# Moving work at the seams of a fused attention and mixture-of-experts kernel

### What is the reference?

```python
def _L0_attn_ref(x, W_qkv, b_qkv, W_out, b_out):   # H = 16 heads of 32
    q, k, v = heads(x @ W_qkv + b_qkv)
    q_prime, k_prime = relu(q), relu(k)
    kv_cos = einsum('bhld,bhle->bhde', k_prime * cos_w, v)      # kv_sin with sin_w
    context = einsum(q_cos, kv_cos) + einsum(q_sin, kv_sin)
    norm = einsum('bhld,bhd->bhl', q_cos, k_cos.sum(2)) + einsum(q_sin, k_sin.sum(2))
    return (context / (norm[..., None] + EPS)) @ W_out + b_out

def _L0_ffn_ref(x, choice_w, w1, w2):
    probs = softmax(einsum('bsd,ed->bse', x, choice_w))
    G, I = top_k(swapaxes(probs, -1, -2), S * 2 // E)
    x_in = take_along_axis(x[:, None], I[..., None], axis=2)
    x_mlp = einsum('bekf,efd->bekd', silu(einsum('bekd,edf->bekf', x_in, w1)), w2)
    return zeros_like(x).at[b_idx, I].add(G[..., None] * x_mlp)

xn = layernorm(x)
return x + _L0_attn_ref(xn, ...) + _L0_ffn_ref(xn, ...)
```

### Which lines change?

Six things are moved or left out.

- GpSimd splits the output weights in blocks 1 and 2 of the first batch, in four portions, two copies or subtractions each, and no longer in the first block; ScalarE waits for them from block 4 on.
- The search keeps a candidate in which the bit is already set, and takes it away with one operation where too few were counted; `hit` becomes a word of PSUM, `miss`. In the first steps the search stands behind the division, two bits are settled in step 3, and TensorE takes the counts at other places of steps 2 to 4. In step 0, half a projection of q now stands ahead of the transposed probabilities.
- The first expert's list is made in the last projection block of the second batch.
- Of the norm of the second batch's first block, the first half's four passes over the rows are made in steps 8, 10, 12 and 14 of the context stage.
- Weights, rows and gains for a ninth expert are neither loaded nor split nor gathered; the loops of SyncE and GpSimd take 7 turns, and GpSimd's last expert stands behind its loop. ScalarE waits for the scatter of the expert before at its semaphore, not at one that GpSimd passes on.
- The subtraction that splits the transposed output stands behind the division in steps 1 and 2 on VectorE, and ahead of it from step 3 on, as before.

```diff
@@ gpsimd
-            pool.wait_ge(w_in[O], 16)
-            for k in range(KD):
-                nc.gpsimd.tensor_copy(wo_hi[:, k, :], raw_weights(O)[:, k, :]).then_inc(wo_hi_ready, 1)
-            for k in range(KD):
-                pool.wait_ge(wo_hi_ready, k + 1)
-                nc.gpsimd.tensor_tensor(wo_lo[:, k, :], raw_weights(O)[:, k, :], wo_hi[:, k, :].bitcast(F32), ALU.subtract
-                                        ).then_inc(wo_ready, 1)
+            def out_weights(c, half):
+
+                for k in (2 * half, 2 * half + 1):
+                    if c == 1:
+                        pool.wait_ge(w_in[O], 16)
+                        nc.gpsimd.tensor_copy(wo_hi[:, k, :], raw_weights(O)[:, k, :]).then_inc(wo_hi_ready, 1)
+                    elif c == 2:
+                        pool.wait_ge(wo_hi_ready, k + 1)
+                        nc.gpsimd.tensor_tensor(wo_lo[:, k, :], raw_weights(O)[:, k, :], wo_hi[:, k, :].bitcast(F32),
+                                                ALU.subtract).then_inc(wo_ready, 1)
...
                     base_copy(c)
+                    if b == 0:
+                        out_weights(c, 0)
                     pool.wait_ge(k_read, AHEAD + (b * NBLK + c) * TPB + 3)
                     base_bias(c)
+                    if b == 0:
+                        out_weights(c, 1)
...
-                    pool.wait_ge(rows_turned, (e * UNITS + u + 1) * TPB)
-                    apart(pool)
-                    gather((u + 1) % UNITS)
+                    if u < UNITS - 1 or not last:
+                        pool.wait_ge(rows_turned, (e * UNITS + u + 1) * TPB)
+                        apart(pool)
+                        gather((u + 1) % UNITS)
...
+            with pool.Fori(0, E - 1) as e:
+                expert(e, False)
+            expert(E - 1, True)
@@ sync
+            def store_normed(j, s, made=None):
+                sp.wait_ge(xn_ready, j * TPB + (2 * s + 2 if made is None else made))
...
                 if b < B - 1:
-                    store_normed(n + NBLK, 0)
-                    next_x(n + NBLK + 1, 0)
-                    store_normed(n + NBLK, 1)
+                    store_normed(n + NBLK, 1, 2)
...
                 if b < B - 1:
+                    store_normed(n + NBLK, 0, TPB)
+                    next_x(n + NBLK + 1, 0)
@@ scalar
                 first_block(b * NBLK)
-                act.wait_ge(wo_ready, KD)
-                with act.Fori(1, NBLK - 1) as i:
+                if b == 0:
+                    with act.Fori(1, NBLK // 2) as i:
+                        block(i)
+                    act.wait_ge(wo_ready, KD)
+                with act.Fori(NBLK // 2 if b == 0 else 1, NBLK - 1) as i:
                     block(i)
...
-                    if u == 0:
-                        act.wait_ge(expert_added, AHEAD + e)
-                    else:
+                    if u == 0 and e > 0:
+                        act.wait_ge(added[B - 1], e * (16 * SLOT_TILES))
+                    elif u > 0:
...
-                        rows_hi(n + 1, tt)
+                        if n + 1 < E * UNITS:
+                            rows_hi(n + 1, tt)
...
-                        if u == UNITS - 1:
+                        if u == UNITS - 1 and e < E - 1:
@@ vector
+            def norm_turned(s, tt, turn):
+
+                dve.wait_ge(tr_done, turn * TPB - 2 + 2 * s)
+                nc.vector.tensor_scalar(
+                    xn[:, 2 * s + tt, :].rearrange("p (k i j) -> p i k j", k=KD, i=HPG),
+                    x_half[s][:, tt, :].rearrange("p (i k j) -> p i k j", k=KD, i=HPG), mv[:, s, tt, 0:1],
+                    rstd[:, s, tt:tt + 1], ALU.subtract, ALU.mult).then_inc(xp_ready, 1)
+
+            def norm_tile_store(s, tt):
+                src = x_half[s]
+                nc.vector.tensor_scalar(src[:, tt, :], src[:, tt, :], mv[:, s, tt, 0:1], rstd[:, s, tt:tt + 1],
+                                        ALU.subtract, ALU.mult).then_inc(xn_ready, 1)
...
+            def first_marks(c):
+
+                if c == 0:
+                    dve.wait_ge(xn_stored[0], 16 * B * NBLK)
+                    dve.wait_ge(pieces_turned, B * (NBLK - 2) * TPB)
                     list_head(0, 0, 0, first_hi, first_pay)
-                elif t in (3, 5, 7, 9):
-                    list_part(0, 0, 0, (t - 3) // 2, first_lo[:, (t - 3) // 2, :, :])
+                list_part(0, 0, 0, c, first_lo[:, c, :, :])
...
                 if b < B - 1:
-                    norm_half(n_last + 1, 0, 2, False)
+                    norm_half(n_last + 1, 0, None, False)
+                else:
+                    for c in range(3):
+                        first_marks(c)
...
+                    if b == B - 1:
+                        if t == 0:
+                            first_marks(3)
+                        elif t == 1:
+                            list_tail(0, 0, None, 7)
+                        elif t == 2:
+                            list_rows(0, 0, 7)
...
                     if b < B - 1 and t == 2:
-                        norm_store(0)
                         norm_store(1)
...
                 def count(s):
 
-                    me.did(nc.vector.tensor_tensor(cand[:, :], thr[:, :], bit[:, s:s + 1], ALU.bitwise_or))
-                    me.wait()
                     nc.vector.tensor_scalar(mark, probT, cand[:, :].bitcast(F32), None, ALU.is_ge, ALU.add,
                                             accum_out=cnt[:, 0:1]).then_inc(route_dve, 1)
 
                 def settle(s):
 
                     dve.wait_ge(route_pe, b * ROUTE + s + 2)
-                    me.did(nc.vector.tensor_scalar(hit[:, :], ps[:, 7, 0:1], float(CAP) - 0.5,
-                                                   bit[:, NT + s:NT + s + 1].bitcast(F32), ALU.is_ge, ALU.mult))
+                    me.did(nc.vector.tensor_scalar(miss, ps[:, 7, 0:1], float(CAP) - 0.5,
+                                                   bit[:, NT + s:NT + s + 1].bitcast(F32), ALU.is_lt, ALU.mult))
                     me.wait()
-                    me.did(nc.vector.tensor_tensor(thr[:, :], thr[:, :], hit[:, :], ALU.bitwise_or))
+                    if s < BITS - 1:
+                        me.did(nc.vector.scalar_tensor_tensor(cand[:, :], miss, bit[:, s + 1:s + 2], cand[:, :],
+                                                              ALU.bitwise_or, ALU.bitwise_xor))
+                    else:
+                        me.did(nc.vector.tensor_tensor(thr[:, :], miss, cand[:, :], ALU.bitwise_xor))
                     me.wait()
...
                 def step(t, ring):
                     par = ring % 2
-                    if t >= 2:
-                        search(t)
+                    if t == 3:
+                        next_bit(2)
+                    elif 3 < t <= BITS:
+                        next_bit(t)
...
-                    if t < 2:
-                        search(t)
-                    if t >= 1 and not (t > NT):
-                        dve.wait_ge(oT_hi_ready, b * NT + t)
-                        nc.vector.tensor_tensor(oT_lo[:, 1 - par, :], ps[:, 6, :], oT_hi[:, 1 - par, :].bitcast(F32),
-                                                ALU.subtract).then_inc(oT_ready, 1)
+                    if 3 <= t <= NT:
+                        turned_out_lo(t - 1, 1 - par)
...
                         nc.vector.tensor_tensor(o4, o4, r4, ALU.mult).then_inc(o_ready, 1)
+                    if 1 <= t <= 2:
+                        turned_out_lo(t - 1, 1 - par)
+                    if t == 0:
+                        search_start()
+                    elif t == 1:
+                        count(0)
+                    elif t == 2:
+                        next_bit(1)
+                    elif t == 3:
+                        next_bit(3)
...
+                    if b < B - 1 and t in (8, 10):
+                        norm_turned(0, t // 2 - 4, 2)
+                    elif b < B - 1 and t in (12, 14):
+                        norm_tile_store(0, t // 2 - 6)
                     if b == B - 1:
-                        first_marks(t)
                         first_unit(t)
@@ tensor
+                    if b == B - 1:
+                        if t == 1:
+                            first_list()
+                        elif t == 2:
+                            spread(0, 7)
...
+                def counted(k):
+                    exchange(k)
+                    nc.tensor.matmul(ps[:, 7, 0:1], same_block, cnt[:, 0:1], start=True, stop=True).then_inc(route_pe, 1)
...
                     if t == 0:
+                        q_half(2, 4, 1)
                         exchange(0)
                         for h in range(2):
                             last = nc.tensor.transpose(ps[:, 7, h * P:(h + 1) * P], probE[:, h * P:(h + 1) * P], ident)
                         last.then_inc(route_pe, 1)
-                        q_half(2, 4, 1)
-                    if 1 <= t <= BITS:
-                        exchange(t)
```

(94 more changed lines are left out.)

### Where does the old version spend its time?

One profiled execution on the slowest core, in us unless ns is written; L12 is line 12 of the kernel. 1 busy time (PEld: TensorE's weight loads), 2 busy tenths in 40 slices (PEclk: granted clock), 3 DMA queues, 4 the chain that ended last, 5 costly groups with the idle time before them and its releaser, 6 DMA issues.

```text
span 2409.6 us, 34867 instructions
## 1 busy us (share of the span) xinstructions
PE 2364.5 (98%) x12586; PEld 2006.1 (83%) x12586; DVE 1401.0 (58%) x2730; ACT 839.1 (35%) x1470; POOL 1106.8 (46%) x980
## 2 busy tenths in 40 slices
PE   7999999999999999999999999999999999999997
PEld 6899978888999888888888888888888888888886
DVE  7777788967776888643543543543543544444433
ACT  4455444444454445322322322322223223223222
POOL 2000024400000246666566665665665665765765
PEclk9999999999999999999999999999999999999998
DMA  7555433445453434622522522522523423423322
GB/s 189 168 120 157 121 61 53 56 95 161 121 146 99 76 55 70 152 51 45 121 48 46 119 47 45 120 45 48 120 44 53 116 44 64 104 46 72 94 44 44
DMA packets 128139, 209.66 MB, mean 87 GB/s; under 512 B 28728, under 2 KB 53944, under 8 KB 127808
## 3 DMA queue, kind: packets, MB, share of 16 engines
q0 software_dynamic: 57728, 119.09, 27.6%
q1 hardware_dynamic: 70336, 89.68, 12.9%
HBM read 124.54 MB, written 100.93 MB: 94 GB/s over the span
## 4 chain that ended last, share of the span: by engine, by line
PE 93%; DVE 5%; ACT 1%; issue 1%; DMA 1%; POOL 0%; SPq 0%; DVEq 0%; ACTq 0%; POOLq 0%
PE ps L1291 30%; PE ps L1292 29%; PE ps L1293 29%; PE ps L1387 2%; PE ps L1519 1%; PE ps L1318 1%; DVE work L1229 0%; DVE thr L1141 0%; DVE stats L785 0%; DVE work L1212 0%; DMA xo<-in_L_attn_x_dram 0%; DMA normed_rows<-xo 0%; DVE qT L1004 0%; PE ps L1505 0%; DVE xT_lo L846 0%
## 5 line engine op out<-in xcount | busy, mean ns | idle before, releaser
L449 POOL DMA_INDIRECT rows<-normed_rows,idx_row x528 | 563.7, 1068 | 209.0 <-issue 209.0
L1291 PE MATMUL ps<-xi_hi,w_hi 128*128 128x512 f32 x1024 | 404.3, 395 | 0.0
L1291 PE MATMUL ps<-w_hi,h_hi 128*128 128x512 f32 x1024 | 402.3, 393 | 0.0
L1292 PE MATMUL ps<-xi_lo,w_hi 128*128 128x512 f32 x1024 | 400.4, 391 | 0.0
L1292 PE MATMUL ps<-w_lo,h_hi 128*128 128x512 f32 x1024 | 399.4, 390 | 0.0
L1293 PE MATMUL ps<-w_hi,h_lo 128*128 128x512 f32 x1024 | 399.1, 390 | 0.0
L1293 PE MATMUL ps<-xi_hi,w_lo 128*128 128x512 f32 x1024 | 398.7, 389 | 0.0
L1259 DVE CAST h_hi<-hf 128x512 fp32r<-128x512 f32 x256 | 111.5, 436 | 411.2 <-ACT hf L748 410.9
L546 POOL DMA_INDIRECT out_dram<-y,idx x128 | 221.4, 1730 | 273.1 <-ACT y L767 260.3
L748 ACT ACTIVATE hf<-ps 128x512 f32<-128x512 f32 x256 | 153.1, 598 | 519.4 <-PE ps L1293 519.4
L1293 PE MATMUL ps<-wq_hi,xT_lo 128*128 128x256 f32 (+2 forms) x768 | 246.4, 321 | 0.0
(11 more groups left out here) (174 smaller groups left out, 4217.4 us busy)
## 6 DMA issues: line engine op xcount, KB each, us to landing
w_raw<-in_L_ffn_w_dram SPq DMA_DIRECT2D x36, 512.0 KB, 8.1
w_raw<-in_L_ffn_w_dram SPq DMA_DIRECT2D x9, 2048.0 KB, 9.1
xo<-in_L_attn_x_dram SPq DMA_DIRECT2D x32, 512.0 KB, 4.5
normed_rows<-xo SPq DMA_DIRECT2D x32, 512.0 KB, 4.7
out_dram<-bo POOLq DMA_DIRECT2D x16, 1024.0 KB, 9.2
out_dram<-xo POOLq DMA_DIRECT2D x64, 256.0 KB, 3.9
xn<-normed_rows SPq DMA_DIRECT2D x96, 128.0 KB, 2.4
rows<-normed_rows,idx_row POOLq DMA_INDIRECT x528, 2.6
```

Source lines behind the costliest of these rows:

```text
L449: nc.gpsimd.indirect_dma_start(rows[:, tt, a, :], None, pieces[:, :], bass.IndirectOffsetOnAxis(ap=idx_row[:, b, tile, a:a + 1], axis=0)). ...
L1291: nc.tensor.matmul(dst, a_hi, b_hi, start=start, stop=False, skip_group_check=True)
L1292: nc.tensor.matmul(dst, a_hi, b_lo, start=False, stop=False, skip_group_check=True)
```

### How long did it take before?

| | |
|---|---|
| time, median of 3 runs | 2411.73 us (2411.46 to 2414.36) |
| the profiled execution | 2411.47 us |
| its span in the trace | 2409.6 us |
| TensorE (PE) busy | 2364.5 us, 98% |
| VectorE (DVE) busy | 1401.0 us, 58% |
| ScalarE (ACT) busy | 839.1 us, 35% |
| GpSimd (POOL) busy | 1106.8 us, 46% |
| chain that ended last | PE 93%, DVE 5%, ACT 1%, issue 1%, DMA 1% |

### What was predicted before the run?

TensorE was taken as the bound, never pausing in the expert stage and projection blocks, with gains only where it waits between stages. 2.5 + 3 + 6 - 1.5 = 10 us off 2411.7 gave 2401.7 us, range 2397 to 2407.

### What happened to the run time?

The kernel now needs 0.83% less time.

The changed kernel takes 2392.82 us (median of 4 runs, 2391.29 to 2393.37) against 2412.3 us before: a ratio of 0.9917, 95% interval 0.9904 to 0.9930, or 19.5 us off where 10 were forecast. The profiled execution took 2391.29 us.

The account below looks back on a forecast made before the run.

Parts of the forecast that it names:

- the seams: Between the stages, where TensorE waits for VectorE: 15.8 us idle in four stretches, where the change can win.
- dropping the ninth expert takes work from engines that don't end the span: nothing: Ninth expert's loads, splits and gathers left out: claimed to win no time.
- The search: Context stages: moved behind the division, counted within about 3 us at the first's start and about 6 us in the second.
- The second context stage: Second batch, 800 to 880 us: list's marks leave and the search moves, about 6 of 8.1 idle us won.
- The marks: VectorE's operations for the first expert's list, up to 2.60 us each, said to hold TensorE in second context stage steps.
- The first seams: First block without the output weights' split, about 2.5 us won; last projection block and first context stage's start, about 3.
- What was given back: Split meeting VectorE in blocks 1 and 2, list ahead of the last block's first tile: about 1.5 us lost together.
- The rival of the forecast: GpSimd's eight pieces and contended marks hold TensorE in projections without slack, about 11 and 5 us: 2418 us; slower 0.04.
- The way to the other side: Strongest case for a slower kernel: about 11 and 5 us lost in projections against 10 won, 2418 us; chance 0.04.

### Why the prediction fell short

**The outcome and its main cause.** The kernel went from 2412.3 to 2392.8 us, 19.5 us off where 10 were forecast. The main cause of the surplus is GpSimd's end, which the forecast put at nothing: 6.0 of the 20.2 us that the span lost lie behind TensorE's last matmul. With GpSimd's old loop and its wait for the last scatters put back into the changed kernel, it took 2398.2 us, 5.4 us more, with 14.97 instead of 9.26 us behind the last matmul. The other 14.2 us were won ahead of it, where the forecast had its 10, between the stages, at the seams where VectorE kept TensorE waiting. Part of them hangs on something that the forecast did not name, one word of the search that moved from SBUF to PSUM: with that word alone back in SBUF the kernel took 2397.9 us, 5.1 us more, with a wait of 1.6 us in each context stage that is not there otherwise. Each figure is the loss when one thing is taken back out of the changed kernel. The two were not taken out together, and the second lies inside what was forecast for the context stages, so they are no shares of a sum. By the times alone, as ratios to the kernel before with their 95% intervals, each stands at the edge of the noise (0.9944, 0.9928 to 0.9961, and 0.9946, 0.9928 to 0.9964, against the changed kernel's 0.9917, 0.9904 to 0.9930); the traces show both plainly.

**The step that failed: "dropping the ninth expert takes work from engines that don't end the span: nothing".** It looked at work, and the end was made by order. GpSimd ended each expert by waiting for its scatters to land and passing that on to ScalarE. At the last expert this put the 5 us from the scatter's issue to its landing ahead of a closing drain of 7.9 us, in a row. With ScalarE waiting for the scatters itself, GpSimd need not, and the drain runs beside the scatter's landing. Behind the last matmul the span has 15.3 us with loop and wait, 12.6 with the wait alone, 11.3 with the loop alone and 9.3 with neither: 3.3 to 3.7 us are the wait's and 2.0 to 2.4 the loop's, with the ninth expert's gathers in it. And GpSimd did end the span. The tail of 15 us stood in the profile before: the chain's last piece, a scatter of 1.90 us, began at 2395.92 us in a span of 2409.6. It was passed over as fixed.

**The search: right in direction, mis-sized in what it holds.** The change was read as an order, the search behind the division, which wins at the first steps. The traces add the operand. The settling of one number per partition took up to 1.57 us beside GpSimd's subtraction of 1.6 us when it read two tensors in SBUF, and 0.22 us beside the same subtraction when one of them was in PSUM. Where it met no such subtraction it took 0.16 us (0.22 at most) with both in SBUF. The Trainium skill says as much: "Advanced Engine Details and Errata", section GPSIMD Details, has the Pool engine share a read and a write interface with VectorE, with conflicts where VectorE's instruction has two SBUF inputs. The trace agrees, at 1.57 against 0.22 us. By that rule VectorE wins more than a microsecond at a settling that falls beside GpSimd. Of TensorE's time it is 3.4 us in each context stage of the changed kernel, a wait of 1.6 and half a clock behind it, since only the step that settles two bits is short of VectorE.

**The second context stage: forecast 6 us off, measured 8.1.** The start gave 0.7 and steps 2 to 13 gave 7.4 us. The forecast set the whole span's waits for the division (5.1 us) and the combination (4.0) against the second batch's stretches; 3.8 and 2.6 us of them fall there, and the rest at the start of the first context stage. The marks were named as the reason and are a part: with the list put back, 4.0 of the 7.4 us are lost, less 1.1 us that leave the projection. The other 3.4 us are the search's, and with the list back and the word in SBUF they go as well.

**The first seams: forecast 2.5 and 3 us off, measured 4.1 and 5.2** (1.8 in the last projection block, 3.4 at the context stage's start). The waits were sized about right. What was left out is that a wait can be paid twice: before the change, stretches of 3.41 us at a granted clock of 0.5 followed the waits in both places, 1.7 us each.

The Trainium skill, "TensorE: Matmul & The Clock Gate", section What's actually happening, has the clock gated by how busy the engine has been. The trace agrees where stretches at 0.5 follow waits, though not after each: behind a wait of 1.75 us in block 2 the changed kernel's profiled execution kept the full clock, and that of the kernel with the split alone did not (136.3 us). Where the stretch comes, a wait of 1.77 us costs about 3.5.

**What was given back: forecast 1.5 us, measured 3.9.** Blocks 1 and 2 lost 2.8 us and the last projection block 1.1. The second was sized on VectorE, whose gap did hold the marks with 0.60 us to spare; TensorE's 32 small matmuls of the list, 0.95 us of the chain before, had come along into a stage that has no slack. The first is a subtraction of VectorE that took 3.35 us instead of 0.69 beside two pieces of GpSimd's split. The split alone, moved in the kernel before, gained nothing: 0.9994, 0.9984 to 1.0003. The rival of the forecast had the right place for this and four times the size, 11 us.

**The way to the other side** did not come about; nothing that was given back is near what was won. With GpSimd's old end the kernel takes 2398.2 us, within the range that was given (2397 to 2407). With only the search's word back in SBUF it takes 2397.9 us, which is within it too. Added to the 10 us that were forecast, the 6.0 at the end would give 2395.7 us, already below the range; the 14.2 us won ahead of it would by themselves give 2397.5, just inside.

**What stays open.** Why GpSimd's drain takes 7.9 us behind its loop and 6.3 us with the last expert written out behind the loop was not taken apart, and the loop was put back only together with the ninth expert's gathers, so what each of these costs is not shown. Half a norm in the context stage was not tried alone; its 1.8 us are read from the two traces, where the same matmul at the end of that block comes that much earlier, and they come out the same in every kernel that has this part.

### To carry to other kernels

Read what lies behind the last matmul as a stage of its own: which engine closes last, and what it waits for that another could wait for. Where a tiny operation of VectorE now and then takes as long as GpSimd's current one, count its operands in SBUF, and put one in PSUM. Before moving work into a gap of one engine, look at what moves along on the others, and price a wait of TensorE with the half-clock stretch that may follow.

### What was not expected of the hardware?

- GpSimd's closing drain takes 6.3 to 9.2 us, and begins before its scatter has landed where nothing holds it: it ran from 2381.0 to 2389.2 us while the last packet landed at 2385.7. In none of these runs did it end before the landing.
- A VectorE operation on one element in each partition took up to 1.74 us beside GpSimd with its tensors in SBUF, and 0.22 us with one of them in PSUM.
- About the same wait of TensorE is followed by half the clock in one kernel's execution and not in another's: of the eight kernels traced with the split in blocks 1 and 2, each with a wait of about 1.75 us in block 2, four show the 3.41 us stretch there (at 136 to 138 us) and four do not.
